# One more pair of small units, and a new table of stores, in a DLRM interaction tower on one core

## The chip, the core and the metric

The kernel runs on one NeuronCore of a Trainium2 chip (trn2). The metric is the device time of one execution in microseconds. The core has five engines that run side by side, each with a queue of its own: PE (TensorE, matrix products), DVE (VectorE), ACT (ScalarE), POOL (GpSimd) and SP (SyncE). ACT, POOL and SP also issue the DMA transfers.

## The reference

For 512 samples, 24 rows of 16 numbers are looked up in 24 tables. A "compressed interaction" of three layers follows, and then a small MLP:

```python
e = stack([tbl_f[ids[:, f]] for f in range(24)], axis=1)      # 512 x 24 x 16
X0 = Xk = e
for W in (W0, W1, W2):                                        # 24*24x64, 24*64x64, 24*64x64
    Wr = W.reshape(24, Xk.shape[1], 64)
    Xk = einsum('bfd,bhd,fho->bod', X0, Xk, Wr)
    outs.append(Xk.sum(axis=2))
h = concatenate(outs + [dense_ctx], axis=1)                   # 512 x 208
h = maximum(h @ W_top1 + b_top1, 0)
h = maximum(h @ W_top2 + b_top2, 0)
y = h @ W_top3
```

## The kernel before, in words

The samples are worked on in units, 18 of them: four of 16 samples and then fourteen of 32 (`SIZES`). All engines go through the units in order, and semaphores tie them together. One unit takes this way:

- **Gather** (POOL, L205): indirect DMAs of 128 table rows each into `emb`, 96 in all, three for a unit of 16 and six for a unit of 32.
- **Store** (`store`, L137 to L140, three DMAs that ACT issues; SP issues two of unit 0): the unit's rows go from `emb` to `x0_rows` in HBM in another layout. A store waits for the unit's gathers.
- **Load** (`load`, L158 and L166, SP): `x0_rows` is read back twice, spread over the 128 partitions as `rx` and `ax`, in pieces by `PIECES`; L177 reads it a third time as `x0c`. A load waits for its unit's store (L153, L155) and for free buffers (three of `rx`, four of `ax`, six of `x0c`). SP issues the loads strictly in order.
- **Layer 1**: DVE multiplies `ax` with `rx` into `z1` (`layer1`, L219), PE multiplies by the weights (`main1`, L303), ACT copies the result out of PSUM (`x1_copy`).
- **Layer 2**: PE replicates x1 over the partitions into the PSUM tile `ring` (`replicate`, L315), of which there is one; DVE multiplies it with `ax` in three instructions (`layer2`, L233); PE multiplies by the weights (`main2`, L327); ACT copies x2 out (`x2_copy`). DVE also sums x1 (L268).
- **Layer 3** is reduced to sums of outer products: ACT sorts `x0c` (`x0_sort`), PE turns it and x2 (L338, L347), ACT copies x2 (`x2t_copy`) and builds a block matrix in eight instructions (`bd_build`, L491), PE multiplies (`outer_sums`, L361), and ACT copies the sums out (`g_copy`).

After the last unit come the product with W2 (L414) and the MLP (L368, L425, L431, L440).

Each engine's program is one loop over the units, written out by hand. The order changes once, at `SWITCH = 7`, a unit's number. Up to unit 7 ("early order") DVE does the layer-1 product of unit u+1 between the second and the third layer-2 product of unit u, and the replication of unit u+1 then waits for the third. From unit 7 on ("late order") the layer-1 product of unit u+2 comes after the third layer-2 product of unit u, so the replication has that time to run:

```python
layer2(u, 0); layer2(u, 1)
if u <= SWITCH: layer1(u + 1)
layer2(u, 2)
if SWITCH <= u < LAST - 1: layer1(u + 2)
```

ACT's loop over u holds the stores of later units, by three tables from the loop's u to the unit stored: `START_STORES` behind the x2 copy of unit u-1, `MID_STORES` behind `g_copy(u - 2)`, and `END_STORES` behind `x1_copy(u + 1)`. For u above `SWITCH` the x1 copy stands further ahead in the loop, and the middle and the end place are one and the same. While ACT issues a store, or waits for its gathers, its other work stands.

Of the kernel before, what the change touches and what calls it, by code (L numbers as in the profile page):

```python
# [6 lines left out]

B, F, D = 512, 24, 16
H = 64
SMALL = 4  # L10
SIZES = [16] * SMALL + [32] * 14
UNITS = len(SIZES)
STARTS = [sum(SIZES[:u]) for u in range(UNITS)]
LAST = UNITS - 1
SWITCH = 7
WARM = 10
FIRST_STORES = 3
START_STORES = {0: 3, 1: 4, 6: 9, 7: 10, 8: 11}
MID_STORES = {4: 7, 5: 8, 8: 12, 9: 13, 10: 14, 11: 15, 12: 16, 13: 17}
END_STORES = {2: 5, 3: 6}  # L20
PIECES = [1] + [2] * 3 + [4] * 3 + [2] * 11
UB = max(SIZES)
NS = UB // 2 * D
NU = 2 * NS
# [12 lines left out]
def dlrm_tower(nc, table, ids, dense_t, w0a, w0b, w1, w2, wt1, bt1, wt2, bt2, wt3,  # L37
# [8 lines left out]
    def landed(u, buffers):  # L46

        return 16 * sum(PIECES[w] for w in range(u % buffers, u + 1, buffers))

    with ExitStack() as ctx:  # L50
# [74 lines left out]
        def rows_of(u):  # L125
            m = SIZES[u] * I * D
            return x0_rows[u][0:V * m].rearrange("(v m) -> v m", m=m)

        def store(eng, u, parts=(0, 1)):

            n = SIZES[u]
            eng.wait_ge(gathered[u], 16 * I * n // 16)
            first = STARTS[u] * F // 128
            src = emb[:, first:first + I * n // 16].rearrange("p (h i) d -> p h (i d)", i=I)
            dst = rows_of(u).rearrange("(c h a) (b n) -> c (a b) h n", c=2, h=n // 16, b=n)
            if 0 in parts:
                eng.dma_start(dst[0], src).then_inc(stored[u], 16)  # L137
            if 1 in parts:
                eng.dma_start(dst[1][:, :, 0:2 * D], src[:, :, D:3 * D]).then_inc(stored_again[u], 16)
                eng.dma_start(dst[1][:, :, 2 * D:3 * D], src[:, :, 0:D]).then_inc(stored_again[u], 16)  # L140

        @block.sync
        def _(sp):
            def load(u):

                m = SIZES[u] * I * D
                rows = rows_of(u)
                piece = m // PIECES[u]
                parts = [slice(k * piece, (k + 1) * piece) for k in range(PIECES[u])]

# [60 lines left out]
        def _(dve):  # L211
# [25 lines left out]
            def s1_by_sample(first, end):  # L237

                n = SIZES[first]
                at = slice(STARTS[first], STARTS[end - 1] + n)  # L240
                half = slice(at.start // 2, at.stop // 2)
                for s in range(2):
                    cp = nc.vector.tensor_copy(
                        in_a[0:H, at].rearrange("p (u s b) -> p u s b", s=2, b=n // 2)[:, :, s],
                        s1[s * H:(s + 1) * H, half].rearrange("p (u b) -> p u b", b=n // 2))
                return cp
# [7 lines left out]
            for u in range(UNITS):  # L254
# [5 lines left out]
                if u == LAST:  # L260
                    dve.wait_ge(s1_done, LAST)
                    s1_by_sample(0, SMALL)
                    s1_by_sample(SMALL, LAST)
                layer2(u, 2)
# [178 lines left out]
        @block.scalar  # L443
        def _(act):
            def copy(dst, src):
                return nc.scalar.activation(dst, src, ACT.Copy)  # L446

            def x1_copy(u):
                ns = SIZES[u] // 2 * D
                act.wait_ge(l1_done, u + 1)  # L450
                if u >= 2:
                    act.wait_ge(rep_done, u - 1)
                    act.wait_ge(s1_done, u - 1)
                copy(x1_sb[:, u % 2, 0:ns], x1_ps[:, 0:ns]).then_inc(x1_copied, 1)

            def x2_copy(u):
                ns = SIZES[u] // 2 * D
                act.wait_ge(l2_done, u + 1)
                if u >= 1:
                    act.wait_ge(x2_turned, u)  # L460
                copy(x2_sb[:, 0:ns], x2_ps[:, 0:ns]).then_inc(x2_copied, 1)

            def x2t_copy(u):
                act.wait_ge(x2_turned, u + 1)
                if u >= 1:
                    act.wait_ge(g_done, u)
                m = SIZES[u] // 16 * 128
                copy(x2t[:].rearrange("p g c -> p (g c)")[:, 0:m], ps6[:, 0:m]).then_inc(x2t_copied, 1)

            def x0_sort(u):  # L470
                q = SIZES[u] // GB
                act.wait_ge(x0c_in[u % XCB], 16 * (u // XCB + 1))
                if u == 0:
                    act.wait_ge(x0i_zeroed, 1)
                if u >= 1:
                    act.wait_ge(x0_turned, u)
                for i in range(I):
                    cp = copy(x0i[i * 32:i * 32 + q * U], x0c[0:q * U, u % XCB, :, i])
                cp.then_inc(x0_sorted, 1)

            def bd_build(u):

                q = SIZES[u] // GB
                act.wait_ge(x0_turned, u + 1)
                if u >= 2:
                    act.wait_ge(g_done, u - 1)
                src = ps7[:, 4 * GC:4 * GC + I * 32].rearrange("p (i x) -> p i x", i=I)[:, :, 0:q * U]
                src = src.rearrange("p i (n w) -> p n i w", w=4)
                for b in range(GB):
                    dst = bd[:, u % 2, 0:q, :, 0:FH, b].rearrange("p q c (i w) -> p (q c) i w", w=4)  # L490
                    cp = nc.scalar.activation(dst, src, ACT.Copy, scale=mask_sb[:, b:b + 1])  # L491
                cp.then_inc(bd_done, 1)

            def g_copy(u):
                q = SIZES[u] // GB
                act.wait_ge(g_done, u + 1)
                copy(g_sb[:, :, STARTS[u]:STARTS[u] + SIZES[u]].rearrange("p k (q b) -> p q k b", b=GB),
                     ps7[:, 0:q * GC].rearrange("p (q k b) -> p q k b", q=q, b=GB)).then_inc(g_copied, 1)

            act.wait_ge(mask_in, 16)  # L500
            copy(bd[:, :, :, :, FH, :].rearrange("p a q c b -> p (a q c) b"),
                 mask_sb[:].rearrange("p (a b) -> p a b", a=1).to_broadcast([128, 16, GB]))
            act.wait_ge(consts_in, 32)
            nc.scalar.activation(x0i[:].rearrange("p b d -> p (b d)"), eye_sb[0:I * 32], ACT.Copy,
                                 scale=0.0).then_inc(x0i_zeroed, 1)
            store(act, 0, parts=(0,))
            for u in range(1, FIRST_STORES):
                store(act, u)
            x1_copy(0)
            for u in range(UNITS):  # L510
                if u >= 1:
                    x2_copy(u - 1)
                if u in START_STORES:
                    store(act, START_STORES[u])
                if SWITCH < u < LAST:
                    x1_copy(u + 1)
                x0_sort(u)
                if u >= 2:
                    g_copy(u - 2)
                if u in MID_STORES:  # L520
                    store(act, MID_STORES[u])
                if u <= SWITCH:
                    x1_copy(u + 1)
                if u in END_STORES:
                    store(act, END_STORES[u])
                if u >= 1:
                    x2t_copy(u - 1)
                bd_build(u)
            g_copy(LAST - 1)
            x2_copy(LAST)  # L530
            x2t_copy(LAST)
            g_copy(LAST)

            act.wait_ge(z3_done, 1)
            copy(in_b[0:H, 0:B // 2], x1_ps[0:H, 0:B // 2]).then_inc(z3_ready_a, 1)
            act.wait_ge(w_in, 16 * 8)
            for q in range(0, Q1, 2):
                act.wait_ge(h1_done, q + 1)
                nc.scalar.activation(h1[:, q], ring[:, q], ACT.Relu, bias=bt1_sb[:, q:q + 1])\
                    .then_inc(h1_ready_a, 1)  # L540
            act.wait_ge(h2_done, 1)
            nc.scalar.activation(h2[:, 0], x1_ps[:], ACT.Relu, bias=bt2_sb[:, 0:1]).then_inc(h2_ready_a, 1)
# [57 lines left out]
```

## Time and profile before

| | |
|---|---|
| median of 3 runs | 210.27 us (209.67 to 211.22) |
| the profiled execution's own time | 210.52 us |
| its span, first to last instruction | 208.7 us |
| busy: PE, DVE, ACT, POOL | 85%, 70%, 38%, 49% of the span |
| packets of the loads' queue / the stores' queue / the gathers' queue | 48.1% / 5.5% / 5.1% of 16 DMA engines' span |
| mean granted TensorE clock | 0.992 of full speed |

Times of the trace count from the span's start. Busy shares are averages over a start that waits for the first gathers, a middle in which gathers, stores, loads and the engines all run, and an end without transfers; so the waits are read by stretch.

### The profile page before, as it was taken

What the parts mean: (1) busy time and instruction counts of PE and PEld (TensorE: products, weight loads), DVE (VectorE), ACT (ScalarE), POOL (GpSimd) and SP (SyncE); (2) the same over time, 40 slices, a digit from 0 to 9 for tenths busy, and PEclk for the clock granted to TensorE, in tenths of its full rate; (3) what the DMA queues carried; (4) which work ended last, traced back from release to release, by engine and by line L of the source; (5) the groups of instructions that cost most, each with busy time, mean ns of one, the idle gap of its engine ahead of it and who ended that gap; (6) DMA issues with size and microseconds to landing.
All of it is one profiled execution on the core that took longest, in us unless ns stands there. A gap on an engine that the chain in (4) does not pass through costs nothing.

```text
span 208.7 us, 4516 instructions
## 1 busy us (share of the span) xinstructions
PE 178.4 (85%) x1790; PEld 120.6 (58%) x1790; DVE 146.2 (70%) x107; ACT 79.9 (38%) x277; POOL 103.1 (49%) x100
## 2 busy tenths in 40 slices
PE   0094887697889898949799999999999998899995
PEld 0083866475465667527466666667667675556541
DVE  1003786669898979297979899899999978610213
ACT  3000338525435353520616445364554545620310
POOL 3777877787878778787877877700000000000000
PEclk9999699999999999999999999999999999999999
DMA  4374865857898676876869978995779300000000
GB/s 112 76 168 101 237 187 144 207 154 192 233 250 196 158 188 159 186 184 160 231 128 252 245 170 199 223 253 138 201 191 288 100 0 3 0 3 0 0 0 0
DMA packets 30631, 30.88 MB, mean 148 GB/s; under 512 B 16818, under 2 KB 24114, under 8 KB 30611
## 3 DMA queue, kind: packets, MB, share of 16 engines
q1 hardware_dynamic: 14674, 28.25, 48.1%
q10 hardware_dynamic: 12864, 1.55, 5.5%
q0 software_dynamic: 3072, 0.79, 5.1%
q8 instruction: 14, 0.23, 0.5%
q14 instruction: 7, 0.05, 0.1%
HBM read 29.01 MB, written 1.57 MB: 147 GB/s over the span
## 4 chain that ended last, share of the span: by engine, by line
PE 37%; POOL 37%; issue 11%; DMA 8%; DVE 3%; ACT 1%; SPq 1%; ACTq 0%; DVEq 0%
POOL emb L205 37%; PE x_ps L327 16%; PE x_ps L431 3%; PE ps L361 3%; DMA emb<-table,idx_sb 3%; PE ring L315 3%; PE x_ps L303 3%; PE x_ps L414 3%; DMA ax<-x_rows 2%; PE ring L368 2%; DVE z L233 2%; DMA x_rows<-emb 2%; PE ring L425 2%; PE ps L347 1%; ACT bd L491 1%
## 5 line engine op out<-in xcount | busy, mean ns | idle before, releaser
L205 POOL DMA_INDIRECT emb<-table,idx_sb x96 | 102.9, 1071 | 31.8 <-issue 28.9
L233 DVE TENSOR_TENSOR z<-ring,ax 128x2048 f32<-128x2048 f32 (+1 forms) x54 | 108.3, 2047 | 14.1 <-PE ring L315 14.0
L327 PE MATMUL x_ps<-z,w_sb 128*64 128x256 f32 (+1 forms) x864 | 95.4, 364 | 11.0 <-DVE z L233 7.2
L327 PEld LDWEIGHTS x_ps<-z,w_sb 128*64 128x64 f32 x864 | 60.2, 140 | 37.4 <-ACT x_sb L446 11.5
L219 DVE TENSOR_TENSOR z<-ax,rx 128x1536 f32<-128x1536 f32 (+1 forms) x18 | 28.4, 1576 | 21.7 <-DMA rx<-x_rows 12.1
L491 ACT ACTIVATE bd<-ps,mask_sb 128x96 f32<-128x96 f32 (+1 forms) x144 | 35.4, 438 | 0.3 <-PE ps L338 0.2
L446 ACT ACTIVATE x_sb<-x_ps 128x256 f32<-128x256 f32 (+1 forms) x36 | 13.1, 370 | 48.8 <-PE x_ps L303 37.9
L303 PE MATMUL x_ps<-z,w_sb 128*64 128x256 f32 (+1 forms) x216 | 24.1, 357 | 3.2 <-DVE z L219 3.2
L315 PE MATMUL ring<-x_sb,sel_sb 32*128 32x256 f32 (+1 forms) x288 | 18.9, 377 | 2.1 <-ACT x_sb L446 1.1
L303 PEld LDWEIGHTS x_ps<-z,w_sb 128*64 128x64 f32 x216 | 14.8, 137 | 9.8 <-DVE z L219 4.7
L446 ACT ACTIVATE x0i<-x0c 32x128 f32<-32x128 f32 (+1 forms) x54 | 16.4, 304 | 10.2 <-issue 9.8
L446 ACT ACTIVATE g_sb<-ps 128x416 f32<-128x416 f32 (+1 forms) x18 | 8.6, 478 | 24.0 <-PE ps L361 19.7
L315 PEld LDWEIGHTS ring<-x_sb,sel_sb 32*128 32x128 f32 x288 | 12.4, 184 | 5.4 <-ACT x_sb L446 3.9
L446 ACT ACTIVATE x2t<-ps 128x256 f32<-128x256 f32 (+1 forms) x18 | 6.5, 359 | 23.5 <-PE ps L347 13.3
L361 PEld LDWEIGHTS ps<-bd,x2t 128*64 128x64 f32 x256 | 13.7, 137 | 2.9 <-ACT bd L491 0.7
L375 PE MATMUL ring<-sel_sb,eye_sb 128*128 128x256 f32 x20 | 6.5, 498 | 10.1 <-DMA x_rows<-emb 10.1
L361 PE MATMUL ps<-bd,x2t 128*64 128x104 f32 x256 | 14.9, 253 | 0.3 <-ACT bd L491 0.3
L375 PEld LDWEIGHTS ring<-sel_sb,eye_sb 128*128 128x128 f32 x20 | 5.1, 261 | 11.1 <-issue 10.1
L347 PE MATMUL ps<-eye_sb,x_sb 128*128 128x128 f32 x32 | 7.4, 302 | 0.0
L347 PEld LDWEIGHTS ps<-eye_sb,x_sb 128*128 128x128 f32 x32 | 3.5, 141 | 6.3 <-issue 6.2
L431 PE MATMUL x_ps<-z,wt_sb 128*128 128x512 f32 x16 | 7.0, 592 | 0.0
L268 DVE TENSOR_REDUCE s<-x_sb 128x16 f32<-128x256 f32 (+1 forms) x18 | 6.9, 381 | 0.0
(31 smaller groups left out, 44.1 us busy)
## 6 DMA issues: line engine op xcount, KB each, us to landing
ax<-x_rows SPq DMA_DIRECT2D x23, 384.0 KB
rx<-x_rows SPq DMA_DIRECT2D x23, 384.0 KB
rx<-x_rows SPq DMA_DIRECT2D x18, 192.0 KB
ax<-x_rows SPq DMA_DIRECT2D x18, 192.0 KB
emb<-table,idx_sb POOLq DMA_INDIRECT x96, 2.6
w_sb<-w SPq DMA_DIRECT2D x2, 384.0 KB, 5.0
x_rows<-emb ACTq DMA_DIRECT2D x14, 48.0 KB, 4.0
x0c<-x_rows SPq DMA_DIRECT2D x14, 48.0 KB
```

What stands on the lines that cost most here:

```text
L205: nc.gpsimd.indirect_dma_start(out=emb[:, g, :], out_offset=None, in_=table[:, :], in_offset=bass.IndirectOffsetOnAxis(ap=idx_sb[:, g:g + ...
L219: nc.vector.tensor_tensor(z1[:, u % 2, :, 0:n * D].rearrange("p i (b d) -> p i b d", d=D), ax[:, u % AXB, 0:m].rearrange("p (b i d) -> p i ...
L233: nc.vector.tensor_tensor(z2[:, u % 2, i, 0:J * n * D].rearrange("p (j s n) -> p j s n", j=J, s=2), right[:, :, :, 0:n // 2 * D], left, AL ...
L303: mm = nc.tensor.matmul(x1_ps[s * H:(s + 1) * H, 0:ns], w0_sb[:, i], z1[:, u % 2, i, s * ns:(s + 1) * ns], start=(i == 0), stop=(i == I - 1))
L315: mm = nc.tensor.matmul(ring[:, t, jj * NS:jj * NS + ns], sel_sb[at, jj], x1_sb[at, u % 2, 0:ns], start=True, stop=True)
L327: mm = nc.tensor.matmul(x2_ps[s * H:(s + 1) * H, 0:ns], w1_sb[:, i, j], z2[:, u % 2, i, at], start=(i == 0 and j == 0), stop=(i == I - 1 a ...
L347: tp = nc.tensor.transpose(ps6[:, g * 128:(g + 1) * 128], x2_sb[:, g * 128:(g + 1) * 128], eye_sb[:])
L361: mm = nc.tensor.matmul(ps7[c * H:(c + 1) * H, q * GC:(q + 1) * GC], x2t[:, g, s * H:(s + 1) * H], bd[:, u % 2, q, c].rearrange("p k b -> ...
L375: nc.tensor.matmul(ring[:, k % 4, 0:256], eye_sb[:], sel_sb[:].rearrange("p j n -> p (j n)"), start=True, stop=True)
L431: mm = nc.tensor.matmul(bank[:], wt2_sb[:, q, m * 128:(m + 1) * 128], h1[:, q], start=(q == 0), stop=(q == Q1 - 1))
L446: return nc.scalar.activation(dst, src, ACT.Copy)
L491: cp = nc.scalar.activation(dst, src, ACT.Copy, scale=mask_sb[:, b:b + 1])
```

## The change

Unit 4 of before (32 samples, 64 to 95) is cut into two units of 16, so that there are 19 units: six of 16 and thirteen of 32. All numbers from there on go up by one; `SWITCH = 7` stays. The three tables of stores become two, with other places. `PIECES` still cuts the first load into one piece, the other small ones into two, two wide ones into four (three before) and the rest into two.

```diff
-SMALL = 4
-SIZES = [16] * SMALL + [32] * 14
+SMALL = 6
+SIZES = [16] * SMALL + [32] * 13
...
-START_STORES = {0: 3, 1: 4, 6: 9, 7: 10, 8: 11}
-MID_STORES = {4: 7, 5: 8, 8: 12, 9: 13, 10: 14, 11: 15, 12: 16, 13: 17}
-END_STORES = {2: 5, 3: 6}
-PIECES = [1] + [2] * 3 + [4] * 3 + [2] * 11
+START_STORES = {0: 3, 1: 4, 3: 6, 4: 7, 7: 10, 8: 11, 9: 12}
+END_STORES = {1: 5, 5: 8, 6: 9, 9: 13, 10: 14, 11: 15, 12: 16, 13: 17, 14: 18}
+PIECES = [1] + [2] * 5 + [4] * 2 + [2] * 11
...
-                if u in MID_STORES:
-                    store(act, MID_STORES[u])
```

What this does to the instructions shows in three places. In these listings `x1_sb<-x1_ps` is an x1 copy, `x2_sb<-x2_ps` an x2 copy, `x0i<-x0c` a sort, and a DMA row with `gathered_n` begins the store of unit n. The lines of the kernel after are one less than those of before.

ACT in iterations 1 and 2, from the x1 copy of unit 2 to that of unit 3 and what follows, before:

```order
L446 ACTIVATE x1_sb<-x1_ps 128x128 [waits s1_done,rep_done,l1_done]
L446 ACTIVATE x2t<-ps6 128x128 [waits x2_turned]
L491 ACTIVATE bd<-ps7,mask_sb 128x4x12 [waits x0_turned]
L491 ACTIVATE bd<-ps7,mask_sb 128x4x12 x7
L446 ACTIVATE x2_sb<-x2_ps 128x128 [waits x2_turned,l2_done]
L446 ACTIVATE x0i<-x0c 16x128 [waits x0_turned,x0c_in_2]
L446 ACTIVATE x0i<-x0c 16x128 x2
L446 ACTIVATE g_sb<-ps7 128x2x13x8 [waits g_done]
L446 ACTIVATE x1_sb<-x1_ps 128x128 [waits s1_done,rep_done,l1_done]
L137 DMA x0_rows<-emb 128x2x48 [waits gathered_5]
L139 DMA x0_rows<-emb 128x2x32
L140 DMA x0_rows<-emb 128x2x16
```

and from the same x1 copy of unit 2 after:

```order
L445 ACTIVATE x1_sb<-x1_ps 128x128 [waits s1_done,rep_done,l1_done]
L136 DMA x0_rows<-emb 128x48 [waits gathered_5]
L138 DMA x0_rows<-emb 128x32
L139 DMA x0_rows<-emb 128x16
L445 ACTIVATE x2t<-ps6 128x128 [waits x2_turned]
L490 ACTIVATE bd<-ps7,mask_sb 128x4x12 [waits x0_turned]
L490 ACTIVATE bd<-ps7,mask_sb 128x4x12 x7
L445 ACTIVATE x2_sb<-x2_ps 128x128 [waits x2_turned,l2_done]
L445 ACTIVATE x0i<-x0c 16x128 [waits x0_turned,x0c_in_2]
L445 ACTIVATE x0i<-x0c 16x128 x2
L445 ACTIVATE g_sb<-ps7 128x2x13x8 [waits g_done]
L445 ACTIVATE x1_sb<-x1_ps 128x128 [waits s1_done,rep_done,l1_done]
```

The second half of the cut unit (5 in the new count) is stored in iteration 1, behind the x1 copy. The wide store that stood behind the x1 copy of unit 3 (5 before, 6 after) isn't there any more; it comes three places later, behind the x2 copy of unit 2 in iteration 3.

ACT around the store that is number 7 before and 8 after, before:

```order
L446 ACTIVATE g_sb<-ps7 128x2x13x8 [waits g_done]
L137 DMA x0_rows<-emb 128x2x48 [waits gathered_7]
L139 DMA x0_rows<-emb 128x2x32
L140 DMA x0_rows<-emb 128x2x16
L446 ACTIVATE x1_sb<-x1_ps 128x256 [waits s1_done,rep_done,l1_done]
```

and after:

```order
L445 ACTIVATE g_sb<-ps7 128x2x13x8 [waits g_done]
L445 ACTIVATE x1_sb<-x1_ps 128x256 [waits s1_done,rep_done,l1_done]
L136 DMA x0_rows<-emb 128x2x48 [waits gathered_8]
L138 DMA x0_rows<-emb 128x2x32
L139 DMA x0_rows<-emb 128x2x16
```

The store has gone from ahead of the x1 copy to behind it. This x1 copy is that of the same samples in both (unit 5 before, 6 after).

DVE on the samples of the units that are 6 and 7 before and 7 and 8 after (L219, one line up after, is the layer-1 product; `ax_in_3` and `rx_in_1` belong to unit 7, `ax_in_0` and `rx_in_2` to unit 8, and so on, in both), before:

```order
L233 TENSOR_TENSOR z2<-ring,ax 128x2048 [waits l2_done,rep_done]
L233 TENSOR_TENSOR z2<-ring,ax 128x2048
L219 TENSOR_TENSOR z1<-ax,rx 128x1536 [waits l1_done,ax_in_3,rx_in_1]
L233 TENSOR_TENSOR z2<-ring,ax 128x2048
L268 TENSOR_REDUCE s1<-x1_sb 128x16 [waits x1_copied]
L233 TENSOR_TENSOR z2<-ring,ax 128x2048 [waits l2_done,rep_done]
L233 TENSOR_TENSOR z2<-ring,ax 128x2048
L219 TENSOR_TENSOR z1<-ax,rx 128x1536 [waits l1_done,ax_in_0,rx_in_2]
L233 TENSOR_TENSOR z2<-ring,ax 128x2048
L219 TENSOR_TENSOR z1<-ax,rx 128x1536 [waits l1_done,ax_in_1,rx_in_0]
L268 TENSOR_REDUCE s1<-x1_sb 128x16 [waits x1_copied]
```

and after:

```order
L232 TENSOR_TENSOR z2<-ring,ax 128x2048 [waits l2_done,rep_done]
L232 TENSOR_TENSOR z2<-ring,ax 128x2048
L218 TENSOR_TENSOR z1<-ax,rx 128x1536 [waits l1_done,ax_in_0,rx_in_2]
L232 TENSOR_TENSOR z2<-ring,ax 128x2048
L218 TENSOR_TENSOR z1<-ax,rx 128x1536 [waits l1_done,ax_in_1,rx_in_0]
L267 TENSOR_REDUCE s1<-x1_sb 128x16 [waits x1_copied]
L232 TENSOR_TENSOR z2<-ring,ax 128x2048 [waits l2_done,rep_done]
L232 TENSOR_TENSOR z2<-ring,ax 128x2048 x2
L218 TENSOR_TENSOR z1<-ax,rx 128x1536 [waits l1_done,ax_in_2,rx_in_1]
L267 TENSOR_REDUCE s1<-x1_sb 128x16 [waits x1_copied]
```

Before, the first of the two units is in the early order, and the layer-1 product of the wide unit after next stands at the end of the second one only. After, it stands at the end of the first already: in samples the change of order comes one wide unit earlier, because `SWITCH` is a unit's number.

## Rows read from the trace of the kernel before

**Rows 1.** Page, part 4: the chain that ended last, its first line

```profile
PE 37%; POOL 37%; issue 11%; DMA 8%; DVE 3%; ACT 1%; SPq 1%; ACTq 0%; DVEq 0%
```

**Rows 2.** Waits of SP's DMA queue: line, releaser: total us, times, longest

```profile
SPq L155 <- DMA x_rows<-emb: 72.9, 15, 9.1
```

**Rows 3.** Groups by line and form, DVE: busy us, mean ns | idle before, releaser

```profile
L219 DVE TENSOR_TENSOR z<-ax,rx 128x1536 f32<-128x1536 f32 x14 | 24.6, 1754 | 8.6 <-issue 8.6
...
L268 DVE TENSOR_REDUCE s<-x_sb 128x16 f32<-128x256 f32 x14 | 5.8, 412 | 0.0
```

**Rows 4.** Timeline of DVE: start us, us, instruction [idle before]

```profile
41.78 1.76 DVE L219 TENSOR_TENSOR z<-ax,rx 128x1536 f32<-128x1536 f32 x1 [0.70 <-issue]
...
61.54 1.75 DVE L219 TENSOR_TENSOR z<-ax,rx 128x1536 f32<-128x1536 f32 x1
...
88.69 1.76 DVE L219 TENSOR_TENSOR z<-ax,rx 128x1536 f32<-128x1536 f32 x1 [3.68 <-issue]
...
90.69 6.68 DVE L233 TENSOR_TENSOR z<-ring,ax 128x2048 f32<-128x2048 f32 x3
...
98.43 1.76 DVE L219 TENSOR_TENSOR z<-ax,rx 128x1536 f32<-128x1536 f32 x1 [1.06 <-issue]
...
117.69 1.76 DVE L219 TENSOR_TENSOR z<-ax,rx 128x1536 f32<-128x1536 f32 x1 [0.75 <-issue]
```

**Rows 5.** Timeline of the DMA issues of SP (loads) and ACT (stores)

```profile
78.81 1.18 SPq L158 DMA_DIRECT2D rx<-x_rows  x2
...
79.23 0.37 ACTq L137 DMA_DIRECT2D x_rows<-emb  x1
...
88.85 1.16 SPq L158 DMA_DIRECT2D rx<-x_rows  x2
...
107.94 0.37 ACTq L137 DMA_DIRECT2D x_rows<-emb  x1
...
108.45 1.17 SPq L158 DMA_DIRECT2D rx<-x_rows  x2
...
112.80 1.17 SPq L158 DMA_DIRECT2D rx<-x_rows  x2
...
124.83 0.37 ACTq L137 DMA_DIRECT2D x_rows<-emb  x1
...
125.16 1.16 SPq L158 DMA_DIRECT2D rx<-x_rows  x2
...
132.66 1.16 SPq L158 DMA_DIRECT2D rx<-x_rows  x2
```

**Rows 6.** Stretches: busy us by engine, PEclk, DMA share, GB/s

```profile
77.70:80.30 2.60, 1.97 (x20) 1.26 (x18) 2.60 (x2) 0.38 (x2) 1.89 (x2) 1.00 0.17 16
...
109.90:124.00 14.10, 13.41 (x139) 9.22 (x137) 13.35 (x9) 7.70 (x28) 11.05 (x11) 1.00 1.01 242
```

**Rows 7.** Timeline of PE: replications of units 2 to 5

```profile
32.41 0.73 PE L315 MATMUL ring<-x_sb,sel_sb 32*128 32x128 f32 x16
...
37.92 0.73 PE L315 MATMUL ring<-x_sb,sel_sb 32*128 32x128 f32 x16
...
45.62 1.15 PE L315 MATMUL ring<-x_sb,sel_sb 32*128 32x256 f32 x16
...
55.93 1.15 PE L315 MATMUL ring<-x_sb,sel_sb 32*128 32x256 f32 x16 [0.43 <-DVE z L233]
```

**Rows 8.** Timeline of ACT and SP: stores, x2 copy, loads 5, 7 and 8

```profile
37.60 0.37 ACTq L137 DMA_DIRECT2D x_rows<-emb  x1
...
41.13 0.33 ACT L446 ACTIVATE x_sb<-x_ps 128x128 f32<-128x128 f32 x1
...
42.44 2.45 SPq L158 DMA_DIRECT2D rx<-x_rows  x4
...
58.18 1.16 SPq L158 DMA_DIRECT2D rx<-x_rows  x2
...
68.63 1.16 SPq L158 DMA_DIRECT2D rx<-x_rows  x2
```

## The prediction

> **What bounds the kernel now.** I read the chain first [rows 1]: POOL and PE hold 37% each, 77 us of 208.7, so the run has two parts: an end in which PE's own work is the chain, and ahead of it a stretch in which gathers, stores and loads are. In the first part time is lost where a load is late, up to the last load that anybody waits for. The queue's waits say what loads wait for [rows 2]: 72.9 us of SP's waiting at L155 is for stores to `x0_rows`. A load can't be issued before the store of its own unit has landed.
>
> Who meets a late load is the layer-1 multiplication, L219, on DVE. Its 14 wide instances waited 8.6 us in all [rows 3]; L233 then runs in one piece, three in 6.68 us, after a reduction of 0.41 [rows 3, 4]. A unit with nothing to wait for therefore takes DVE 1.75 + 0.41 + 6.68 = 8.84 us, 8.85 below. In order of time [rows 4]: unit 9's L219 starts at 88.69 after 3.68 of waiting, unit 10's at 98.43 after 1.06, unit 12's at 117.69 after 0.75. Another 0.70 is ahead of unit 4's, at 41.78; that leaves 2.4 us for the other ten. So behind unit 12 little is lost, and I carry one number through this text: when unit 12's L219 starts. The end moves with it.
>
> How loads are paced is in the two queues [rows 5]. Load 9 goes out at 78.81 and store 10 at 79.23, 0.42 later; store 10 lands only when load 10 is issued, 88.85. That is a lockstep of 10.04 us. Between two such loads the DMA engines stand nearly still (share 0.17 from 77.7 to 80.3, [rows 6]). Once it breaks: store 13 goes out at 107.94, 0.51 ahead of load 12 (108.45), and load 13 follows after 4.35 us; the two loads then run back to back at a share of 1.01, 14.1 us for both, 7.05 each [rows 6]. Store 15 leads load 14 by only 0.33 (124.83 against 125.16), and load 15 waits until 132.66, 7.50 later: step kept. So a store that leads the previous load by half a microsecond or more frees the next load.
>
> **The change part by part.** Nothing is computed less. I keep the numbers of before: from unit 5 on, unit n of before is unit n+1 of after, with the same samples; unit 4 becomes two halves, 4a and 4b. The extra unit's instructions on PE and DVE lie in the stretch of the next paragraph and are in its steps; its pieces cost SP one more issue of `x0c`, ahead of waits for stores that are longer.
>
> *The halves.* Before, replications 3 to 5 are 18.0 us apart (37.92 to 55.93, with 45.62 between, [rows 7]). After, three steps fill that stretch. A step of 16 took 5.51 (32.41 to 37.92, [rows 7]); the last one, into a wide unit, took 7.70, of which 0.70 was a wait for load 4 [rows 4, 7] that goes, since 4a is half a load: 7.0. On DVE alone that is 5.5 + 5.5 + 7.0 = 18.0, nothing. But each step has a store on ScalarE, whose chain from 37.60 (store 5) to the next x2 copy at 41.13 [rows 8] takes 3.5, and iteration 1 now issues two stores. I take 5.8 for each 16-step and 0.6 for iteration 1: replication 5 at 57.1, +1.2. Bounds: 0 (all hidden) to +3 (every store of some 1.5 us on the path twice).
>
> *Store 5* moves from the end of iteration 2 (37.60) behind the x2 copy in iteration 3 (41.13 before). With no store in front of it that copy comes a little earlier: store at 40.7, +3.1. Load 5 followed its store by 4.84 with load 4 in flight (37.60 to 42.44, [rows 8]); with the queue free I take 3.5: load 5 at 44.2, +1.8.
>
> *Store 7* stood in the middle of iteration 4. It now stands behind the x1 copy of unit 5, just ahead of replication 5, so at about 56.9, in the middle of load 6. Before, loads 5 to 7 took 15.7 for two (42.44 to 58.18), and load 8 came 10.45 behind (68.63) [rows 8]. In step with 9.4 each (between 7.9 and 10.45): load 6 at 53.6, load 7 at 63.0 (+4.8), load 8 at 72.4 (+3.8). Do these three come in time? From issue to use a load takes 9.6 to 9.9 where somebody waits for it (88.85 to 98.43 and 78.81 to 88.69, [rows 4, 5]), so 9.5 to its end: 53.7, 63.1 and 72.5. In the early order unit 6's L219 starts 5.6 after replication 5 (55.93 to 61.54, [rows 4, 7]), and an early unit takes 9.8 (8.85 and most of the 1.15 us of the replication that DVE waits for, [rows 7]), so DVE asks for unit 5 at 53.2, for unit 6 at 62.7 and for unit 7 at 72.5. They come 0.5 late at most.
>
> *The switch* stays at unit number 7, so in samples it comes one unit earlier: unit 8's L219 moves from inside unit 7 to the end of unit 6. Before, it ran at about 81.0 (88.69 - 3.68 - 2.23 - 1.75). After, unit 7's L219 at 72.5 plus 1.75 and one L233 of 2.23 asks for load 8 at 76.5; it lands at 72.4 + 9.5 = 81.9. So DVE waits 5.4 us here. The gain of the late order, the replication (1.15 us, [rows 7]) that no longer stands between two units, is swallowed by this wait. Then 8.85 per unit: unit 9 at 90.8, 10 at 99.6, 11 at 108.5, 12 at 117.3.
>
> *Do the loads keep up?* The places of the stores from here on are estimates: a replication of the unit, some 3 us for the products and the x2 copy behind it, and the issue. Store 8, behind the x1 copy of unit 6, goes at 66.5, in the middle of load 7. Store 9 keeps its place behind unit 5's x2 copy, now about 70.4, which leads load 8 (72.4) by 2 us: step broken, load 9 at 77, both landed by 73.9 + 14.1 = 88.0, before 90.8. Store 10 at 80.3 goes through that traffic, load 10 at 89, landed 98.6 against 99.6. Store 11 stands behind unit 7's x2 copy, which follows the late L233 of unit 7 and so comes at 94.4, some 3 us later than it needs to: load 11 at 99.6, landed 109.2 against 108.5, a wait of 0.7. Unit 12 then starts at 118.1 instead of 117.69: +0.4.
>
> From there on stores 12 to 17 have the places they had, and the tail is untouched. Sum: before, DVE's waits and the late units put unit 12 at 117.69; after, 81.9 for unit 8, four units of 8.85 and the 0.7 for load 11 put it at 118.0 to 118.1: **+0.4 us**. The profiled execution took 210.52 for a span of 208.7; 210.9 would be its new time, and 0.25 less beside the median of 210.27: 210.7.
>
> **A rule to weigh.** Store 10, issued 0.42 after load 9, took as long as that whole load [rows 5]. The Trainium skill (DMA: Bandwidth & Descriptors, section Queues, rings and completion order) says that each DMA engine takes turns between queues packet by packet. By this, store 8, issued in the middle of load 7, shares the engines rather than waits for the end, and load 8 would come sooner, by an estimate of mine up to 2 us, which takes away the lead of store 9; the time would then be that of the first rival. These rows do not tell the two apart.
>
> **The rivals.** *The step isn't broken (slower).* If load 8 comes at 70.8 or store 9 after 72, the lead is under 0.5 us and store 9 rides through load 8. Then units 9, 10 and 11 start 9.9 apart (88.69 to 98.43 is 9.74, the loads 10.04): 81.5, 91.4, 101.3, 111.2, and unit 12 at 120.1: +2.4, 212.9 by the profile, 212.7 beside the median. For it: in the trace of before store 10 is behind load 9 by 0.42, and both queues follow the same units, so they tend to move together. Against: by my sum load 8 comes 3.8 later than before and store 9 only about 1.
>
> *The start is not held by ScalarE (faster).* If the 16-steps stay at 5.5 and store 5 goes at 39.5, load 8 comes at 70 and store 9 at 69: unit 8 starts at 79.5, and with the step broken unit 12 at 114.9 to 115.5: -2.5, 208.0, or 207.8 beside the median. For it: DVE's own sum over the halves is 0. Against: ScalarE already paces these iterations in before, store by store.
>
> *It does nothing.* POOL's 37% of the chain [rows 1] are gathers, and the change leaves their order and number alone: if they alone set when stores 10 to 12 can go, unit 10 starts at 98.4 as before, and the time is 210.3. Against: 8.6 us of waiting behind a lockstep of SP and ScalarE. This lies inside my own range.
>
> **How the numbers follow.** About 1%, 2.1 us, is what a measurement of this kernel can tell from no change (its three runs lie within 0.7%). My forecast with the case that does nothing: 0.55, from 209.3 to 211.8. The slower rival, with more than my ScalarE terms: 0.23. The faster one: 0.22. The time is that of the forecast; the range reaches to both rivals, 207.4 to 213.0.
>
> **What would show it.** Right: replication 5 (of before's count) near 57, load 8 near 72.4, L219 of unit 8 waiting about 5 us, loads 8 and 9 issued under 5.5 us apart, no L219 wait over 1 us later. Wrong: loads 8 and 9 ten apart (first rival); replication 5 at or before 55.9 and load 8 before 70 (second); a wait of L219 over 2 us ahead of unit 8, for load 5 or 6, which I cost at nothing because they land within 0.7 us of the moment they are asked for; or a new long wait behind unit 12.

## The result, and the profile after

The changed kernel took 210.51 us (median of 18 executions, 208.76 to 211.63); the kernel before, in turn with it on the same chip, took 209.47 (18 executions, 207.16 to 211.22). The ratio is 1.0064, with a 95% interval of 1.0037 to 1.0091: +0.6%, or 1.3 us (0.8 to 1.9); it isn't the quotient of the two medians, which lie 1.0 us apart. The forecast was 210.7 and a ratio of 1.002; the forecast and the measured change both lie within the 1% that I called no change. Measured again on two other chips, the same kernel came out at 0.9989 (0.9956 to 1.0022) and 1.0030 (1.0001 to 1.0060). So the three sets together reach from a gain of 0.4% to a loss of 0.9%; a loss is clear in the first, barely in the third, and not there in the second.

Two single executions don't show this. The profiled one of before took 210.52, 1 us above the median of the 18; that of after took 209.12 (span 207.3), 1.4 below its median. Laid side by side, the traces say that the change gained 1.4 us. What follows is read for where the time goes, and checked on the two other profiles of the changed kernel (own times 211.07 and 209.74, called the second and the third below).

Units, loads and stores have the numbers of before, unless I say "new".

First the page of the changed kernel: its span, the granted clock in 40 slices, and the first line of the chain.

```profile
span 207.3 us, 4709 instructions
...
PEclk9999699999999999699999999999999999999999
...
PE 66%; DMA 13%; DVE 7%; issue 5%; SPq 3%; ACT 3%; POOL 1%; ACTq 1%; DVEq 0%
```

Against [rows 1], PE has gone from 37% to 66% of the chain and POOL from 37% to 1%. In this execution the gathers no longer set when the end comes; from some point early in the run on, PE's own work does. The share itself isn't steady: POOL holds 4% and 2% in the second and the third profile, but the kernel of the first experiment below, profiled twice, has 33% in one profile and 4% in the other. The 6 in the middle of the clock row is new too; it comes back below.

The layer-1 products of DVE, by form (busy us, mean ns | idle before, releaser):

```profile
L218 DVE TENSOR_TENSOR z<-ax,rx 128x1536 f32<-128x1536 f32 x13 | 22.8, 1751 | 6.7 <-issue 6.7
```

They waited 6.7 us instead of 8.6 [rows 3]. Where, the timeline of DVE says (start us, us, instruction [idle before]):

```profile
72.48 2.29 DVE L232 TENSOR_TENSOR z<-ring,ax 128x2048 f32<-128x2048 f32 x1
80.64 1.76 DVE L218 TENSOR_TENSOR z<-ax,rx 128x1536 f32<-128x1536 f32 x1 [5.87 <-issue]
...
82.64 6.68 DVE L232 TENSOR_TENSOR z<-ring,ax 128x2048 f32<-128x2048 f32 x3
89.23 1.75 DVE L218 TENSOR_TENSOR z<-ax,rx 128x1536 f32<-128x1536 f32 x1
...
107.65 1.76 DVE L218 TENSOR_TENSOR z<-ax,rx 128x1536 f32<-128x1536 f32 x1 [0.53 <-issue]
...
116.25 1.75 DVE L218 TENSOR_TENSOR z<-ax,rx 128x1536 f32<-128x1536 f32 x1
```

Of the 6.7 us, 5.87 lie in one place, ahead of unit 8 at 80.64. Before, they were spread out: 0.70 and 0.51 ahead of units 4 and 5, and 3.68, 1.06, 1.15, 0.75 and 0.78 ahead of units 9, 10, 11, 12 and 14 ([rows 4] shows four of the seven). PE's timeline shows what that does to the rest of the run:

```profile
31.20 0.73 PE L314 MATMUL ring<-x_sb,sel_sb 32*128 32x128 f32 x16
...
34.25 1.09 PE L326 MATMUL x_ps<-z,w_sb 128*64 128x128 f32 x16 [1.30 <-issue]
...
37.60 0.73 PE L314 MATMUL ring<-x_sb,sel_sb 32*128 32x128 f32 x16
...
43.12 0.73 PE L314 MATMUL ring<-x_sb,sel_sb 32*128 32x128 f32 x16
...
48.63 0.73 PE L314 MATMUL ring<-x_sb,sel_sb 32*128 32x128 f32 x16
...
55.50 1.15 PE L314 MATMUL ring<-x_sb,sel_sb 32*128 32x256 f32 x16
...
75.20 1.15 PE L314 MATMUL ring<-x_sb,sel_sb 32*128 32x256 f32 x16
76.28 1.95 PE L326 MATMUL x_ps<-z,w_sb 128*64 128x256 f32 x16
82.45 2.59 PE L302 MATMUL x_ps<-z,w_sb 128*64 128x256 f32 x12 [4.22 <-DVE z L218]
85.07 2.46 PE L326 MATMUL x_ps<-z,w_sb 128*64 128x256 f32 x16
...
90.35 1.15 PE L314 MATMUL ring<-x_sb,sel_sb 32*128 32x256 f32 x16
...
99.22 1.15 PE L314 MATMUL ring<-x_sb,sel_sb 32*128 32x256 f32 x16
...
108.08 1.15 PE L314 MATMUL ring<-x_sb,sel_sb 32*128 32x256 f32 x16
```

Read the steps from one replication (L314) to the next. From 75.20 to 90.35 it is 15.15 us; then 8.87, 8.86, 8.87, and so on to the last. 15.15 - 8.87 = 6.3 us are lost in one step, and behind it nothing in this trace: in the step from 99.22 PE is busy for all of its 8.86 us, so these steps are at PE's own pace, and nothing can be won back there either. In the trace of before the same steps were 9.81, 12.64, 10.14, 9.44 and 9.42 (from 75.44 on); the long one is this:

```profile
85.25 1.15 PE L315 MATMUL ring<-x_sb,sel_sb 32*128 32x256 f32 x16
...
97.89 1.15 PE L315 MATMUL ring<-x_sb,sel_sb 32*128 32x256 f32 x16
```

The DMA issues, ACT's stores (L136) and SP's loads (L157):

```profile
27.50 0.33 ACTq L136 DMA_DIRECT2D x_rows<-emb  x1
...
42.08 3.46 SPq L157 DMA_DIRECT2D rx<-x_rows  x4
...
60.13 1.16 SPq L157 DMA_DIRECT2D rx<-x_rows  x2
...
70.17 0.37 ACTq L136 DMA_DIRECT2D x_rows<-emb  x1
70.55 1.17 SPq L157 DMA_DIRECT2D rx<-x_rows  x2
...
77.51 1.18 SPq L157 DMA_DIRECT2D rx<-x_rows  x2
...
88.17 1.17 SPq L157 DMA_DIRECT2D rx<-x_rows  x2
...
98.39 1.16 SPq L157 DMA_DIRECT2D rx<-x_rows  x2
```

These are the store of the first half, 4a, loads 5, 7, 8, 9, 10 and 11, and store 9, which leads load 8 by 0.38. Load 9 follows load 8 after 6.96 us. Before, the same two were 10.18 apart (68.63 to 78.81), with store 9 at 69.29, 0.66 behind load 8, and loads 9 and 10 were 10.04 apart [rows 5, 8].

### The profile page after: what moved, and what is told of

Its sections match the earlier page's. It is cut to its first block, busy times and chain, and to the rows that moved or that the text cites. A ratio compares the mean times of both kernels' runs of the same rounds, so it can differ in the third digit from the quotient of the medians.

```text
span 207.3 us, 4709 instructions
## 1 busy us (share of the span) xinstructions
PE 180.1 (87%) x1867; PEld 121.8 (59%) x1867; DVE 146.3 (71%) x112; ACT 83.2 (40%) x292; POOL 102.0 (49%) x100
## 4 chain that ended last, share of the span: by engine, by line
PE 66%; DMA 13%; DVE 7%; issue 5%; SPq 3%; ACT 3%; POOL 1%; ACTq 1%; DVEq 0%
PE x_ps L326 32%; PE x_ps L302 9%; PE ring L314 7%; DMA rx<-x_rows 5%; PE ps L360 5%; DVE z L232 4%; DMA x_rows<-emb 4%; PE x_ps L430 3%; PE x_ps L413 3%; PE ring L367 2%; PE ps L346 2%; DVE z L218 2%; DMA ax<-x_rows 2%; SPq L157 2%; ACT bd L490 2%
## 5 line engine op out<-in xcount | busy, mean ns | idle before, releaser
L204 POOL DMA_INDIRECT emb<-table,idx_sb x96 | 101.8, 1061 | 31.8 <-issue 29.0
L326 PE MATMUL x_ps<-z,w_sb 128*64 128x256 f32 (+1 forms) x912 | 96.2, 354 | 7.9 <-DVE z L232 4.1
L326 PEld LDWEIGHTS x_ps<-z,w_sb 128*64 128x64 f32 x912 | 60.5, 140 | 34.1 <-issue 8.8
L490 ACT ACTIVATE bd<-ps,mask_sb 128x96 f32<-128x96 f32 (+1 forms) x152 | 36.8, 430 | 0.3 <-PE ps L337 0.2
L445 ACT ACTIVATE x_sb<-x_ps 128x256 f32<-128x256 f32 (+1 forms) x38 | 13.6, 358 | 49.3 <-PE x_ps L302 39.5
L302 PE MATMUL x_ps<-z,w_sb 128*64 128x256 f32 (+1 forms) x228 | 25.5, 360 | 4.8 <-DVE z L218 4.6
L302 PEld LDWEIGHTS x_ps<-z,w_sb 128*64 128x64 f32 x228 | 15.8, 142 | 11.6 <-DVE z L218 6.0
L445 ACT ACTIVATE x0i<-x0c 32x128 f32<-32x128 f32 (+1 forms) x57 | 17.3, 304 | 9.9 <-issue 9.5
L314 PE MATMUL ring<-x_sb,sel_sb 32*128 32x256 f32 (+1 forms) x304 | 19.3, 367 | 1.9 <-ACT x_sb L445 1.1
L314 PEld LDWEIGHTS ring<-x_sb,sel_sb 32*128 32x128 f32 x304 | 12.7, 184 | 5.4 <-ACT x_sb L445 3.7
```

Of the source, the lines that this page charges most:

```text
L204: nc.gpsimd.indirect_dma_start(out=emb[:, g, :], out_offset=None, in_=table[:, :], in_offset=bass.IndirectOffsetOnAxis(ap=idx_sb[:, g:g + ...
L302: mm = nc.tensor.matmul(x1_ps[s * H:(s + 1) * H, 0:ns], w0_sb[:, i], z1[:, u % 2, i, s * ns:(s + 1) * ns], start=(i == 0), stop=(i == I - 1))
L314: mm = nc.tensor.matmul(ring[:, t, jj * NS:jj * NS + ns], sel_sb[at, jj], x1_sb[at, u % 2, 0:ns], start=True, stop=True)
L326: mm = nc.tensor.matmul(x2_ps[s * H:(s + 1) * H, 0:ns], w1_sb[:, i, j], z2[:, u % 2, i, at], start=(i == 0 and j == 0), stop=(i == I - 1 a ...
```

## The experiments

Four theories were set against each other. Theory 1: the change of order, which comes one wide unit earlier in samples, gathers the waits into one long wait of DVE and PE ahead of unit 8, and TensorE's clock falls behind it; that is the loss. Theory 2: the new places of the stores are the loss. Theory 3: the extra unit is. Theory 4, for one run only: behind an x1 copy (the end place) a store stands ahead of the block matrix and the x2 copy, for which PE waits, while behind an x2 copy (the start place) it stands only ahead of a sort that has time. Below, "us" are medians, each against the kernel before on the same chip.

**The order changed one unit later, in the changed kernel**

```diff
-SWITCH = 7
+SWITCH = 8
```

> The changed kernel with SWITCH = 8, so that the order changes at the same samples as before; halves and store places stay. Theory 1 (one long wait of DVE and PE at unit 8, and the clock that falls behind it, are the loss): the 5.9 us wait is gone from that place, the granted clock is back at about 0.992, ratio to before 0.995 to 1.001. Theory 2 (the store places are the loss) and theory 3 (the extra unit is the loss): ratio stays near 1.006.

Measured: 208.67 against 210.08, ratio 0.9950 (0.9912 to 0.9988). It is the only version that came out below before with its interval. It was run again beside the changed kernel on another chip:

> The changed kernel with SWITCH = 8 once more, beside the changed kernel itself on one chip. If the change of order one unit later is worth something: 0.5% or more under the unaltered changed kernel of this call, ratio to before 0.991 to 0.999. If the first result was the chip's: within 0.3% of it.

> The changed kernel unaltered, third measurement: ratio 0.997 to 1.007.

Measured there: 208.97, ratio 0.9984 (0.9955 to 1.0013), and the changed kernel 210.10, ratio 1.0030 (1.0001 to 1.0060). The difference on one chip is 1.1 us, 0.5%. The two intervals against before still touch, but the twelve executions of each, taken straight against each other, have means of 208.99 and 210.04, and resampling them gives an interval of 0.2 to 0.7% for the difference. Theories 2 and 3, by which this version should have stayed near 1.006, don't account for that. The timeline of the second of the late-order runs, DVE's layer-1 products:

```profile
81.71 1.75 DVE L218 TENSOR_TENSOR z<-ax,rx 128x1536 f32<-128x1536 f32 x1
...
88.43 1.76 DVE L218 TENSOR_TENSOR z<-ax,rx 128x1536 f32<-128x1536 f32 x1 [2.77 <-issue]
```

and PE in the same run:

```profile
77.18 1.95 PE L326 MATMUL x_ps<-z,w_sb 128*64 128x256 f32 x16
...
85.90 1.15 PE L314 MATMUL ring<-x_sb,sel_sb 32*128 32x256 f32 x16
```

Unit 8's product comes between two layer-2 products again and starts without a wait; unit 9's waits 2.77. PE works on from 77.18, where it stood for 4.22 us in the changed kernel. The waits are smaller and later. The last replication comes at 170.07 in this run and at 170.77 in the changed kernel's profile on the same chip: 0.7 of the 1.1 us, and as much as the two profiled executions differ (209.05 and 209.74).

**The order changed two units later**

```diff
-SWITCH = 7
+SWITCH = 9
```

> The changed kernel with SWITCH = 9: the order changes one wide unit later than before. Theory 1: one more early unit costs 0.9 us of exposed replication where there is no wait, but the loads hold units 9 to 12 anyway: waits shrink, ratio 0.995 to 1.000, near the first experiment. If the early order itself costs wherever it stands: 1.000 to 1.005.

Measured: 1.0001 (0.9966 to 1.0036), beside the second run of the changed kernel on the same chip at 0.9989. No gain, and it doesn't decide between the two cases set out above; so "later is better" holds for one step, if at all.

**The earlier change of order alone, in the kernel before**

```diff
-SWITCH = 7
+SWITCH = 6
```

> The kernel before with SWITCH = 6 alone: the order changes one wide unit earlier. Theory 1: a wait of 4 to 6 us at unit 8's layer-1 product, clock 0.984, ratio 1.004 to 1.010. Theories 2 and 3: the late order starts earlier for nothing lost, ratio 0.995 to 1.001.

Measured: 0.9992 (0.9958 to 1.0027). Its trace has the long wait (4.79 us ahead of unit 8), yet the kernel isn't slower, where theory 1 had 1.004 to 1.010. With four small units the earlier order costs nothing that can be measured; theory 1 can be worth 0.5% only where the six small units have set the start.

**The places alone, in the kernel before**

```diff
-START_STORES = {0: 3, 1: 4, 6: 9, 7: 10, 8: 11}
-MID_STORES = {4: 7, 5: 8, 8: 12, 9: 13, 10: 14, 11: 15, 12: 16, 13: 17}
-END_STORES = {2: 5, 3: 6}
+START_STORES = {0: 3, 1: 4, 3: 5, 4: 6, 6: 9, 7: 10, 8: 11}
+MID_STORES = {8: 12, 9: 13, 10: 14, 11: 15, 12: 16, 13: 17}
+END_STORES = {4: 7, 5: 8}
```

> The kernel before with the new places of the stores of units 5, 6, 7 and 8 alone, no halves, order changed where it was. Theory 2: ratio 1.005 or more, loads 7 and 8 some 2 to 4 us later than before. Theories 1 and 3: 0.998 to 1.003, because the later loads meet the slack that units 6 to 8 have.

Measured: 1.0007 (0.9974 to 1.0040). Theory 2 falls.

**The sizes with the stores at their old places**

The changed kernel's six small units, with every wide store where it stood before, the numbers one up; in the first kernel the second half is stored in iteration 1 right behind the first half, in the other behind the x1 copy of that iteration, and there `SWITCH` is 8, so that the order too changes at the samples of before.

```diff
-START_STORES = {0: 3, 1: 4, 3: 6, 4: 7, 7: 10, 8: 11, 9: 12}
-END_STORES = {1: 5, 5: 8, 6: 9, 9: 13, 10: 14, 11: 15, 12: 16, 13: 17, 14: 18}
+START_STORES = {0: (3,), 1: (4, 5), 7: (10,), 8: (11,), 9: (12,)}
+MID_STORES = {5: 8, 6: 9, 9: 13, 10: 14, 11: 15, 12: 16, 13: 17, 14: 18}
+END_STORES = {2: 6, 3: 7}
...
```

> The changed kernel with every store back at the place where the same samples were stored before (both halves in iteration 1 ahead of the sort); the halves and the earlier change of order stay. Theory 2: ratio at or under 1.000. Theory 1: loads 7 and 8 come 1 to 2 us earlier, the wait at unit 8 shrinks but stays over 3 us, ratio 1.001 to 1.006. Theory 3: ratio 1.006.

> Six small units, order changed at the same samples as before (SWITCH = 8), the second half stored as in the changed kernel, but the stores of the wide units 6 to 9 (5 to 8 of before) back at their old places. Beside the first experiment it differs only in these four places. If the new places are what makes that one faster than before: ratio 1.000 or more, and behind the first experiment by over 0.5%. If the places don't matter (as with four small units): 0.993 to 0.999.

Measured: 1.0087 (1.0050 to 1.0123) and, with the late order, 1.0118 (1.0063 to 1.0173). The extra unit does cost about 1% if the stores stay where they were: theory 3 holds for this kernel. The new places take that away: with six small units they are worth about what the unit costs, with four they are worth nothing.

**One store back behind an x1 copy**

```diff
-START_STORES = {0: 3, 1: 4, 3: 6, 4: 7, 7: 10, 8: 11, 9: 12}
-END_STORES = {1: 5, 5: 8, ...
+START_STORES = {0: 3, 1: 4, 3: 6, 7: 10, 8: 11, 9: 12}
+END_STORES = {1: 5, 3: 7, 5: 8, ...
```

> The changed kernel with one store moved back: that of the first wide unit but one (7 of the new count, 6 of before) behind the x1 copy of iteration 3 instead of behind the x2 copy of iteration 4. Theory 4 (behind the x1 copy a store stands ahead of the block matrix and of the x2 copy that PE waits for; behind the x2 copy it stands ahead of a sort that has time): PE waits 2 to 3 us for an x2 copy near 47 to 50 us, the step of unit 4 takes 7 to 9.5 us instead of 5.5, ratio 1.005 to 1.012. If the place of this store doesn't matter (it is issued within 1 us of the same time): 0.998 to 1.004.

Measured: 212.35, ratio 1.0104 (1.0041 to 1.0167), on the chip where the changed kernel gave 1.0030. One store (new 7) moved by half an iteration costs about what both kernels above cost: 0.7 to 1% against the changed kernel, from six executions of 210.06 to 213.51. ACT in the changed kernel, where the store stands behind the x2 copy:

```profile
44.91 0.28 ACT L445 ACTIVATE x_sb<-x_ps 128x128 f32<-128x128 f32 x1
44.92 0.37 ACTq L136 DMA_DIRECT2D x_rows<-emb  x1
...
45.88 0.50 ACTq L139 DMA_DIRECT2D x_rows<-emb  x1
46.48 0.95 ACT L445 ACTIVATE x0i<-x0c 16x128 f32<-16x128 f32 x3 [1.29 <-issue]
```

and in the experiment, behind the x1 copy:

```profile
43.70 0.37 ACTq L136 DMA_DIRECT2D x_rows<-emb  x1
44.10 0.49 ACTq L138 DMA_DIRECT2D x_rows<-emb  x1
44.61 2.05 ACTq L139 DMA_DIRECT2D x_rows<-emb  x1
46.77 0.28 ACT L445 ACTIVATE x2t<-ps 128x128 f32<-128x128 f32 x1 [2.94 <-issue]
46.94 1.69 ACT L490 ACTIVATE bd<-ps,mask_sb 128x48 f32<-128x48 f32 x8
48.41 0.34 ACT L445 ACTIVATE x_sb<-x_ps 128x128 f32<-128x128 f32 x1
```

PE in the experiment:

```profile
43.88 0.73 PE L314 MATMUL ring<-x_sb,sel_sb 32*128 32x128 f32 x16
...
48.80 1.09 PE L326 MATMUL x_ps<-z,w_sb 128*64 128x128 f32 x16 [3.17 <-ACT x_sb L445]
...
52.16 0.73 PE L314 MATMUL ring<-x_sb,sel_sb 32*128 32x128 f32 x16
```

In the first fence the x2 copy has begun when the store begins, and a sort stands behind the store. In the second the store holds up the block matrix and the x2 copy at 48.41; PE waits 3.17 us for that, and the step of 16 takes 8.28 us (43.88 to 52.16) instead of 5.51. Theory 4 holds. The kernel before has a store in the same place (store 6, 45.19, behind the x1 copy of iteration 3), but in a step that is wide: the x2 copy is over at 49.04, and PE's products start at 49.27 behind a wait that ended with DVE's product and not with ACT. This fits the places being worth something with six small units only; it wasn't tried by itself.

**The gap filled with useless products**

Behind the long wait TensorE's clock is low. The changed kernel with 12 products more on PE, ahead of the layer-1 product that waits; nobody reads their result, and nothing is left out.

```diff
+FILL = 12
...
+                if u == SWITCH + 1:
+                    pe.wait_ge(x1_copied, u + 1)
+                    for k in range(FILL):
+                        nc.tensor.matmul(x1_ps[:, 0:256], eye_sb[:], sel_sb[:].rearrange("p j n -> p (j n)"),
+                                         start=True, stop=True)
```

> The changed kernel with twelve matrix products without use ahead of the layer-1 product that PE waits some 6 us for in unit 8 (new count); they write x1_ps, which that product overwrites. If the clock that falls behind the wait is a part of the loss: granted clock back at about 0.992 in most runs, ratio 0.997 to 1.003, so 0.7 to 2 us faster than the changed kernel. If the fall costs nothing because DVE and the loads set the pace there: clock back, time as the changed kernel, ratio 1.005 to 1.009.

> The changed kernel unaltered, for a second profile and on the same chip as the others. Ratio 1.003 to 1.010. If the extra time of most runs over the first profile (1.4 us) is load 9 of before's count (10) falling back into step, this profile shows loads 9 and 10 of the new count 9 to 10 us apart and unit 13's layer-1 product at 117.5 or later; if it is the clock, the same load times and the clock of 0.976.

Measured: 0.9999 (0.9963 to 1.0034) with the fill, 0.9989 (0.9956 to 1.0022) for the changed kernel beside it: no difference. By its ratio alone the fill lies in the range that I had set for a clock that costs; the changed kernel beside it, which itself missed its 1.003 to 1.010, takes that away. Its profile shows loads 8 and 9 (new 9 and 10) 4.76 apart, so the step had not come back, and a clock of 0.967. Two stretches of the changed kernel (busy us of PE, PEld, DVE, ACT, POOL, then granted clock, DMA share, GB/s):

```profile
77.00:82.00 5.00, 1.23 (x12) 0.55 (x8) 1.36 (x1) 0.84 (x3) 3.78 (x5) 1.00 0.98 237
82.00:87.00 5.00, 4.52 (x26) 2.51 (x28) 5.00 (x4) 1.19 (x4) 4.04 (x4) 0.66 0.94 208
```

In the first PE stands for most of the time, while the DMA engines are busy at a share of 0.98; in the second it works at a lowered clock. The second stretch with the fill:

```profile
82.00:87.00 5.00, 4.40 (x34) 2.97 (x34) 5.00 (x4) 1.19 (x4) 3.78 (x5) 1.00 0.98 228
```

and PE with the fill (its lines count one up; the 12 products show as 24 records):

```profile
78.12 5.45 PE L386 MATMUL x_ps<-sel_sb,eye_sb 128*128 128x256 f32 x24
83.50 1.52 PE L303 MATMUL x_ps<-z,w_sb 128*64 128x256 f32 x12
85.62 1.95 PE L327 MATMUL x_ps<-z,w_sb 128*64 128x256 f32 x16 [0.60 <-DVE z L233]
...
90.39 1.15 PE L315 MATMUL ring<-x_sb,sel_sb 32*128 32x256 f32 x16
```

The fill keeps the clock at 1.00, and the layer-1 products take 1.52 us instead of 2.59; but the next replication comes at 90.39 against 90.35. The two didn't start alike: with the fill unit 8's product begins at 81.19, 0.55 later. From that product to the replication it is 9.20 us with the fill, as it is at unit 9 of before (88.69 to 97.89), and 9.71, 10.54 and 10.83 in the three profiles of the changed kernel. So at the low clock the replication comes 0.5 to 1.6 us later, and DVE meets that: it waits 0.25, 1.08 and 1.37 us for it. In the third profile:

```profile
92.19 6.68 DVE L232 TENSOR_TENSOR z<-ring,ax 128x2048 f32<-128x2048 f32 x3 [1.37 <-PE ring L314]
```

With the fill this wait is gone, but the layer-1 products of units 11 and 13 then wait 1.44 and 1.07 us, against 0.53 and 0.30, 0.67 and 1.12, and nothing in the three profiles. In the time no gain is seen, and the intervals leave room for some 0.7 us either way. So for the second half of theory 1, the clock, no cost is shown, and neither is that it is free. The first half, the wait itself, stays, with 0.5% between `SWITCH` 7 and 8 on one chip; with `SWITCH = 8` the fall of the clock is gone too, so the 0.5% is that of both.

## Why the prediction was right

- *The switch*: right, in place and size. Forecast: load 8 lands at 81.9 after a wait of 5.4. Measured: unit 8 at 80.64 after 5.87, and at 81.06 after 5.62 and 80.14 after 4.29 in the two other profiles. That the wait swallows what the late order gains is right as well: in the kernel before, the same shift gave 0.9992. What I didn't see is the form: one wait in which PE stands too and its clock falls, ahead of a stretch at PE's own pace.
- *The halves*: the term that failed. I charged 0.3 us of every 16-step and 0.6 in iteration 1 to ScalarE's stores, from replication 3 at 37.92 on, and put replication 5 at 57.1. From replication 3 on the steps took 5.52, 5.51 and 6.87 (37.60 to 55.50) instead of 5.8, 5.8 and 7.0 and the 0.6. Replication 5 came at 55.50, and at 56.16 and 56.57 in the two other profiles, against 55.93 before: instead of +1.2 it is -0.4 to +0.6. The cost of iteration 1 is there, only one step earlier: from replication 2 to 3 it is 6.40 us (6.43 and 6.40 in the other profiles) instead of 5.51, and PE waits 1.30 (at 34.25) for the x2 copy behind the second store. Two things that I missed make up for it. The store of 4a needs three gathers and not six: it goes at 27.50, as soon as the x2 copy ahead of it has begun, where store 4 of before stood until 29.59, 1.7 us behind the end of that copy; replication 2 comes at 31.20, 31.84 and 30.16 instead of 32.41 [rows 7]. And which of ScalarE's work a store holds up decides its cost: a store behind the x2 copy delays a sort and no step of PE's, one behind the x1 copy cost 0.9 us in iteration 1, and 8.28 - 5.51 = 2.8 in the experiment. In before, too, PE waited 1.84 us (to 41.52) for the x2 copy behind store 5, in a step whose excess I had put down to load 4 alone. In the third profile the last step took 8.90, because unit 5's product waited 1.94 us for load 5, which I had put at nothing.
- *Store 5 and load 5* moved with it: load 5 at 42.08 (forecast 44.2), load 8 at 70.55 (forecast 72.4), 1.85 too late. In the sum this was a gain of 1.3 us at unit 8.
- *Do the loads keep up*: loads 9, 10 and 11 were forecast at 77, 89 and 99.6 and came at 77.51, 88.17 and 98.39; the only waits behind unit 8 are 0.53 and 0.30 (0.67 and 1.12 in the second profile, none in the third). The lockstep is broken, as forecast, though 6.96 between loads 8 and 9 is over the 5.5 that I gave as a sign, and 1.12 over the 1. But the rule from which I argued it, that a lead of half a microsecond decides, doesn't hold. Load 8 came at 70.55, earlier than the 70.8 from which on the first rival was to win, and store 9 led it by 0.38 only; load 9 still followed after 6.96. In the third profile the same lead gave 4.47, in the second a lead of 0.55 gave 4.76, and in the kernel before with the early order a store 0.13 behind the load gave 6.06. The distances scatter without a threshold. This doesn't contradict the rule I weighed, of the Trainium skill (DMA: Bandwidth & Descriptors, Queues, rings and completion order), by which engines take turns packet by packet: a store beside a load then takes longer, by how much both have queued, and need not wait for the end. No run tested it by itself.
- *The end moves with unit 12*: right. From unit 12's product to the end of the span it is 91.0 in before (208.7 - 117.69), and 91.05, 91.7 and 91.4 in the three profiles of the changed kernel.
- *The sum*: +0.4 forecast, +1.3, -0.2 and +0.6 us measured on three chips (ratios times about 209.6). By my own terms, with the start as it was, unit 12 should have come before 117.69, and it did: 116.25, 117.64 and 116.52 in the three profiles, 116.8 in the mean, 0.9 earlier. But the execution against which I summed was itself 1.05 above the median of the 18 (210.52 against 209.47), so a typical unit 12 of before is, by estimate, at 116.6; by the medians of before on the other chips (209.65 to 210.08) it is at 116.8 to 117.3. What is left is between -0.5 and +0.2 us. The forecast is right by its mechanism at unit 8; that the sum is right too is in part luck, two errors against each other: a loss at the start that isn't there on balance, and a single execution of before taken as typical. The 1.3 us of the first set is more than these profiles account for. Where the rest lies stays open; the other two sets make it doubtful that there is more to be explained than the scatter from chip to chip.

Of the rivals, *the step isn't broken* fell with loads 8 and 9 being 7 and not 10 us apart, though its condition was met. *The start is not held by ScalarE* was right about the start (store 5 at 39.41, its 39.5) and wrong about the time: unit 8 came at 80.14 to 81.06 and not at 79.5, and unit 12 at 116.25 to 117.64 and not by 115.5. *It does nothing* can't be told from the forecast by the time. Against its reason stands the chain of the three profiles, in which the gathers hold 1, 4 and 2% now; but a share that is 33% and 4% in two profiles of one kernel is no firm sign.

The best version is the changed kernel with `SWITCH = 8`: 0.9950 and 0.9984 of the time before on two chips, the first clear of no change and the second not, and 0.5% below the changed kernel where both ran.

## What to carry to other kernels

When the size of units changes, every table that is keyed by a unit's number moves in samples, here the place of an order switch; check it along with the stores. DMA issues on a compute engine belong behind the instruction for whose result another engine waits and ahead of work with slack: one store on the wrong side of the x2 copy cost about 1%, where PE waited for that copy; in a wide step of the kernel before, where DVE came last, the same place didn't hold PE up. A sum of waits that gets smaller is no gain in itself: 6.7 us of waiting in one place, in which PE stands as well and behind which the run goes at PE's pace, were no better than 8.6 spread out.

## What the runs showed of the hardware

The granted clock fell behind the wait: PE stood for 4.22 us (3.81 and 2.93 in the other profiles), and from 82 to 87 us the clock was 0.66 on average, between its two levels of 1.2 and 2.4 GHz; 0.50 in the second and the third profile, the lower level throughout. Twelve products of L302 took 2.59 us then and 1.52 at full clock. The next replication came 0.5 to 1.6 us later than at full clock, and no difference was seen in the time. The Trainium skill (TensorE: Matmul & The Clock Gate, The HAM clock gate) says that idleness brings the clock down to 1.2 GHz; the rows agree.

Issuing a DMA isn't of fixed length on the issuing engine. ACT's third issue of a store took 2.05 us (at 44.61, with store 7 behind the x1 copy), while SP was issuing a load in four pieces (4.03 us from 43.91), and 0.50 in the changed kernel (45.88); SP's four pieces of load 5 took 3.46 instead of 2.45 [rows 8]. That one disturbs the other isn't shown: the four pieces of load 6 took 3.51 in the changed kernel (50.17), with no store issued between 46.4 and 55.07, and the 0.50 of ACT's issue fell beside four pieces of SP's too (2.48 from 45.64).
